# Moving four of 32 state products and a gate from VectorE to GpSimd, and D x to TensorE, in a Mamba and FFN layer

## Chip, cores and metric

One core of a Trainium2 chip. The metric is device microseconds for one launch of the program. TensorE's granted clock is at either of two levels, 1.2 and 2.4 GHz; the profile gives its mean in a stretch as a share of the higher one.

## What is computed

The input x has 8192 positions of 512 features. Two Mamba blocks work on 256 features each, one along the sequence and one against it; their outputs are added to x, a layer norm follows, then a gated FFN with integer weights, again with residual and layer norm. All arithmetic is float32. Cut to what the change touches:

```python
xc = conv(xh) + conv_b            # 4 taps along the sequence
xc = silu(xc)                     # 512 channels
dt, Bm, Cm = split(xc @ xproj_w.T)
delta = softplus(dt @ dt_w.T + dt_b)
h = h * exp(delta * A) + delta * Bm * xc      # scan, 16 states a channel
y = sum over states of h * Cm
y = y + xc * Dp
y = y * silu(z)
out = y @ out_w.T
```

## The kernel before

The sequence is cut into 16 chunks of T = 512 positions. A chunk step c has two halves (hh = 0 and 1, one for each Mamba block), and a half has 32 ticks k. The order on each engine is written out by hand: each engine's function half(c, hh) walks the 32 ticks and issues at each what the tables of ticks name. The engines share no clock; they meet at counting semaphores. A step before the first chunk (preparation of the first half) and one after the last (FFN of the last chunk) use the same code with parts left out.

**The scan.** At tick k the unit k is scanned: 32 channels with 4 groups of states on the 128 partitions and two further states, 2 x 512 elements in a row. 32 units make the 512 channels of a half. For each unit ScalarE makes the two decays in a PSUM tile dA (two buffers, L618); GpSimd, two ticks ahead (LEAD), makes delta B x into one of eight slots of states (L809, dbu_of); VectorE runs two scans in place in dA (L917); ScalarE saves their last column as carry (L603); VectorE multiplies the unit before by C, from dA into its slot of states (L927, times_c, between the two scans). ScalarE's decays for unit k wait for the product of unit k - 2, which frees its dA buffer.

**The sum.** TensorE adds the products of four units (a quad) over the state groups into a PSUM tile y (sum_y, L462 with fold; quads at ticks 5, 9, 13, ... 29, the last at tick 1 of the next half). Two quads fill y for 128 channels. VectorE then adds D x (y_skip, L901, ticks 3, 11, 19, 27), and GpSimd multiplies by silu(z) (gate_y, L816, two ticks later). TensorE's next y waits until y_skip has read the last. GpSimd may refill a slot of states only when TensorE has summed the quad that lay in it.

**The front**, for the next half, in four blocks b of 128 channels: projection X on TensorE (ticks 2, 5, 8, 11), copy on ScalarE (xh_in; for block b it waits for xc of block b - 2), four taps on ScalarE (L641, two at tick TAP_TICK and two at the next), the adds on GpSimd (conv_add, L821 and L823, ticks 6, 9, 12, 15), tanh on ScalarE and (tanh + 1) times the half on VectorE (xc_silu, L955, both at ticks 8, 10, 13, 16). The factor 0.5 of silu is folded into the weights. When all four xc are there, TensorE makes dt, B and C (P, tick 17), ScalarE copies them (tick 18), then D0 to D3 (ticks 18, 20, 23, 25) give delta: softplus by ScalarE (softplus_terms one tick later, squares two later) and VectorE (four_z one later, factors two later), GpSimd (delta_and_du, three later), and SyncE sends delta to DRAM and back, spread over partitions.

**The rest** fills the ticks between: projections Z of the gate (ticks 10, 14, 22, 30), the out projection O (ticks 6, 7), transposes T (tick 13 of the first half, 9 of the second), 24 gate and up projections G0 to G23 of the FFN (first half from tick 15, second half from tick 11; hid is finished by ScalarE and VectorE one tick later and by GpSimd, L836, two later), and the down projections W (second half, ticks 0 to 5 and 28 to 31), whose results VectorE takes in down_out (L896). All these results pass through three PSUM banks, misc. place_banks gives each job, in the order of the ticks, the bank that comes free first, and a job waits for the bank's last reader. TensorE's float32 matmul counts as two instructions in the profile.

## Time and profile before

| | |
|---|---|
| time, median of 3 runs | 4907.68 us (4904.86 to 4911.08) |
| time of the profiled execution | 4907.35 us |
| its span | 4905.6 us |
| VectorE busy | 92% |
| TensorE busy | 78% |
| GpSimd busy | 75% |
| ScalarE busy | 58% |
| DMA queues' share | 45.5% |
| granted clock, mean | 0.881 |

The busy shares are averages over the span. In a view by engine, PE is TensorE, DVE VectorE, ACT ScalarE, POOL GpSimd and SP SyncE. Ends and starts of neighbouring instructions of one engine overlap a little in the records, so the cost of an instruction in a full queue is better read from start to start than from its length.

### The profile page before, as it was taken

To read this page: it belongs to the slowest core of one execution; us is meant where nothing else is said; L and a number is where in the kernel's file an instruction comes from. 1 tells how busy PE (TensorE), PEld (TensorE's weight loads), DVE (VectorE), ACT (ScalarE), POOL (GpSimd) and SP (SyncE) were. 2 spreads that over 40 slices of the span, in tenths; PEclk is the share of its full clock that TensorE was granted. 3 is DMA by queue.
4 is the path that set the end of the run, shared out by engine and by line. 5 is a ranking of instruction groups with operands and counts; after the bars stand their busy time and mean duration, and the time that the engine had idled before them with its cause. 6 is when DMAs were issued, how large, how long until landed. Compare 5 with 4: busy or idle time off the path is not lost.

```text
span 4905.6 us, 59624 instructions
## 1 busy us (share of the span) xinstructions
PE 3812.8 (78%) x14592; PEld 2158.0 (44%) x14592; DVE 4495.9 (92%) x4653; ACT 2861.3 (58%) x6114; POOL 3675.7 (75%) x2188
## 2 busy tenths in 40 slices
PE   2346978878796887979778696987879688697878
PEld 0013535445353544535445353544535354353556
DVE  3999999999999999999999999999999999999961
ACT  3556566666556556656566656656655665655531
POOL 4777877787787778778778777778778777887731
PEclk6668989999898998989889898988989899898999
DMA  4534544554444544445454354454445454354522
GB/s 127 167 121 137 152 127 151 152 151 129 139 143 135 159 145 130 148 128 157 135 163 139 115 153 128 149 152 149 126 135 152 132 162 143 123 154 125 156 84 79
DMA packets 332329, 680.90 MB, mean 139 GB/s; under 512 B 86848, under 2 KB 88128, under 8 KB 331904
## 3 DMA queue, kind: packets, MB, share of 16 engines
q1 hardware_dynamic: 331904, 676.19, 45.5%
q8 instruction: 150, 2.46, 0.2%
q14 instruction: 275, 2.25, 0.1%
HBM read 583.58 MB, written 92.27 MB: 138 GB/s over the span
## 4 chain that ended last, share of the span: by engine, by line
DVE 42%; PE 35%; issue 13%; SPq 3%; ACT 3%; POOL 1%; DMA 1%; DVEq 1%; ACTq 0%; POOLq 0%
PE misc L462 31%; DVE dA L917 21%; DVE states L927 12%; PE y L462 4%; SPq L394 2%; DVE misc L969 1%; DVE stats L884 1%; ACT dA L618 1%; DMA gate_up_w<-gu_scratch 1%; DVE misc L962 1%; DVE zs L943 1%; DVE hid L949 1%; SPq L375 1%; DVE xc L901 1%; ACT tmp L641 1%
## 5 line engine op out<-in xcount | busy, mean ns | idle before, releaser
L809 POOL TENSOR_TENSOR states<-dd_rep,b_rep 128x1024 f32<-128x1024 f32 x1024 | 2414.2, 2376 | 538.8 <-PE y L462 511.5
L917 DVE TENSOR_TENSOR_SCAN dA<-dA,carry,states 128x512 f32<-128x512 f32 x2048 | 2595.6, 1277 | 40.2 <-ACT dA L618 29.8
L618 ACT ACTIVATE dA<-dd_rep,a_neg 128x512 f32<-128x512 f32 x2048 | 1331.2, 683 | 1167.1 <-DVE states L927 1118.4
L462 PE MATMUL misc<-xnT,gate_up_w 128*128 128x256 f32 x6144 | 1535.9, 410 | 142.6 <-DVE dd L972 76.9
L462 PEld LDWEIGHTS misc<-xnT,gate_up_w 128*128 128x128 f32 x6144 | 1248.3, 207 | 557.9 <-issue 195.0
L927 DVE TENSOR_TENSOR states<-dA,c_rep 128x1024 f32<-128x1024 f32 x1024 | 1233.6, 1205 | 0.0
L462 PE MATMUL y<-states,fold 128*32 128x512 f32 x4096 | 607.0, 718 | 715.2 <-DVE states L927 715.0
L462 PE MATMUL misc<-down_w,hid 128*128 128x512 f32 x1536 | 681.2, 595 | 13.1 <-DVE hid L949 12.7
L462 PEld LDWEIGHTS y<-states,fold 128*32 128x32 f32 x4096 | 119.6, 121 | 1077.5 <-issue 738.7
L462 PE MATMUL misc<-x_in,in_w 128*128 128x512 f32 x1024 | 517.4, 633 | 78.9 <-ACT xnT L711 42.1
L836 POOL TENSOR_TENSOR hid<-hid,up_f 128x256 f32<-128x256 f32 x384 | 279.4, 728 | 260.7 <-DVE hid L949 260.7
L462 PEld LDWEIGHTS misc<-down_w,hid 128*128 128x128 f32 x1536 | 288.0, 190 | 383.1 <-issue 377.5
L828 POOL TENSOR_TENSOR dd<-dd 128x512 f32<-128x512 f32 x128 | 162.4, 1268 | 269.5 <-DVE dd L972 269.5
L719 ACT COPY up_f<-misc 128x256 f32<-128x256 f32 x384 | 140.0, 365 | 369.3 <-PE misc L462 367.1
L821 POOL TENSOR_TENSOR tmp<-tmp 128x1024 f32<-128x1024 f32 x128 | 311.3, 2432 | 58.4 <-ACT tmp L641 58.4
L462 PEld LDWEIGHTS misc<-x_in,in_w 128*128 128x128 f32 x1024 | 197.2, 203 | 335.2 <-issue 236.1
L641 ACT ACTIVATE tmp<-xh,conv_ws 128x512 f32<-128x512 f32 x384 | 261.9, 715 | 57.3 <-POOL xh L823 57.3
L949 DVE SCALAR_TENSOR_TENSOR hid<-hid,misc 128x256 f32<-128x256 f32 x384 | 157.4, 410 | 133.8 <-ACT hid L720 133.7
L462 PE MATMUL misc<-dt_sb,dt_w 32*128 32x512 f32 x256 | 161.0, 714 | 92.7 <-DVE hid L949 85.4
L462 PE MATMUL misc<-out_w,xc 128*128 128x256 f32 x1024 | 228.4, 381 | 5.0 <-POOL xc L816 5.0
L955 DVE SCALAR_TENSOR_TENSOR xc<-xc,xh 128x512 f32<-128x512 f32 x128 | 188.6, 1474 | 30.5 <-ACT xc L650 30.5
L462 PEld LDWEIGHTS misc<-out_w,xc 128*128 128x128 f32 x1024 | 196.0, 191 | 46.2 <-issue 20.8
(62 smaller groups left out, 2891.8 us busy)
## 6 DMA issues: line engine op xcount, KB each, us to landing
dd_rep<-dd_scratch SPq DMA_DIRECT2D x4096, 64.0 KB, 2.1
gate_up_w<-gu_scratch SPq DMA_DIRECT2D x384, 512.0 KB, 4.1
dd_scratch<-dd SPq DMA_DIRECT2D x128, 512.0 KB, 5.1
b_rep<-bc_scratch SPq DMA_DIRECT2D x256, 128.0 KB, 2.9
c_rep<-bc_scratch SPq DMA_DIRECT2D x256, 128.0 KB, 2.9
x_in<-xT_dram SPq DMA_DIRECT2D x32, 512.0 KB, 5.1
res<-x_dram SPq DMA_DIRECT2D x16, 1024.0 KB, 5.5
out_dram<-xn SPq DMA_DIRECT2D x16, 1024.0 KB, 4.4
```

The costliest lines, as they stand in the source:

```text
L462: return nc.tensor.matmul(out_, lhsT, rhs, start=(k == 0), stop=(k == n - 1), skip_group_check=True)
L618: nc.scalar.activation(dA[:, k % 2, j, :], dd_rep[:, r, 0, :], ACT.Exp, scale=a_neg[:, hh, BLK * b + r, 2 * p + j:2 * p + j + 1]).then_inc ...
L641: nc.scalar.activation(tmp4[:, k, :], xh[:, b % 2, k:k + T], ACT.Identity, bias=conv_bs[:, qn, b:b + 1] if k == TAPS - 1 else 0.0, scale=c ...
L719: nc.scalar.copy(up_f[:, f24 % 2, :], misc[:, j.bank, TF:])
L809: nc.gpsimd.tensor_tensor(states[:, k % SLOTS, :, :], dd_rep[:, r, 1, :].unsqueeze(1).broadcast_to([P, 2, T]), b_rep[:, 2 * p:2 * p + 2, : ...
L821: nc.gpsimd.tensor_tensor(tmp4[:, 0:2, :], tmp4[:, 0:2, :], tmp4[:, 2:4, :], ALU.add).then_inc(s_pairs, 1)
L828: nc.gpsimd.tensor_tensor(dd[:, b % 2, 0, :], dd[:, b % 2, 0, :], dd[:, b % 2, 1, :], ALU.add).then_inc(s_delta, 1)
L836: nc.gpsimd.tensor_tensor(hid[:, f24 % FT, :], hid[:, f24 % FT, :], up_f[:, f24 % 2, :], ALU.mult).then_inc(s_hid, 1)
L917: last = nc.vector.tensor_tensor_scan(dA[:, k % 2, j, :], dA[:, k % 2, j, :], states[:, k % SLOTS, j, :], carry[:, hh, BLK * b + r, n1:n1 ...
L927: nc.vector.tensor_tensor(states[:, k % SLOTS, :, :], dA[:, k % 2, :, :], c_rep[:, 2 * p:2 * p + 2, :], ALU.mult).then_inc(s_prod, 1)
L949: nc.vector.scalar_tensor_tensor(hid[:, f24 % FT, :], hid[:, f24 % FT, :], 1.0, misc[:, j.bank, 0:TF], ALU.add, ALU.mult).then_inc(s_freed ...
L955: nc.vector.scalar_tensor_tensor(xc[:, qn, b, :], xc[:, qn, b, :], 1.0, xh[:, b % 2, 0:T], ALU.add, ALU.mult).then_inc(s_xc, 1)
```

## The change

1. POOL_UNITS = (0, 9, 16, 24): for these units VectorE's scans write to the slot of states in SBUF instead of to dA, ScalarE takes the carry there, its next decays wait for the scan and not for the product, and GpSimd multiplies the slot by C in place, at tick k + 2, behind dbu_of.
2. xc_silu is GpSimd's, one tick later than before. ScalarE adds the 1 to the tanh with an Identity activation of its own.
3. D x: VectorE builds eight diagonal matrices from D once at the start; TensorE adds D x as the first matmul of y, ahead of the sums. y_skip is gone. gate_y is VectorE's, one tick after y_skip's old one (ticks 4, 12, 20, 28), and reads y from PSUM. TensorE's next y waits for gate_y.
4. P moves from tick 17 to 18, D0 to D3 from (18, 20, 23, 25) to (19, 21, 24, 26), with what hangs on them. The list of jobs changes with it, and so do the banks: in the first half G2, G3 and G4 then share bank 0, G5 and G6 bank 1; in the second half G18, G19 and G20 share bank 2, G21 and G22 bank 0. Before, G3 and G4 shared bank 0 in the first half, G18, G19 and G20 in the second.

The d_skip and ident tiles exist already. SyncE's loads of C wait for both counts of products. The core of the diff:

```diff
 XC_TICK = (8, 10, 13, 16)
-P_TICK = 17
-D_TICK = (18, 20, 23, 25)
+P_TICK = 18
+D_TICK = (19, 21, 24, 26)
...
+POOL_UNITS = (0, 9, 16, 24)
...
+def products(u, k, by_pool):
+
+    here = sum((i in POOL_UNITS) == by_pool for i in range(k + 1))
+    return u * (len(POOL_UNITS) if by_pool else UNITS - len(POOL_UNITS)) + here
...
-            def sum_y(u, b, p, first):
+            def sum_y(u, q, b, p, first):
 
                 last_unit = 8 * b + BLK * p + BLK - 1
-                pe.wait_ge(s_prod, u * UNITS + last_unit + 1)
-                if p == 0 and not (first and b == 0):
-                    pe.wait_ge(s_skip, u * 4 + b)
+                pe.wait_ge(s_prod, products(u, last_unit, False))
+                pe.wait_ge(s_pool_prod, products(u, last_unit, True))
+                if p == 0:
+                    if not (first and b == 0):
+                        pe.wait_ge(s_gated, u * 4 + b)
+                    nc.tensor.matmul(y[:, :], d_diag[:, q, b, :], xc[:, q, b, :], start=True, stop=False,
+                                     skip_group_check=True)
                 for j in range(2):
                     for r in range(BLK):
                         slot = (8 * b + BLK * p + r) % SLOTS
-                        last = mm(y[GC * r:GC * (r + 1), :], fold[:, :], states[:, slot, j, :], 2 * p + j, N1)
+                        last = mm(y[GC * r:GC * (r + 1), :], fold[:, :], states[:, slot, j, :], 2 * p + j + 1, N1 + 1)
                 last.then_inc(s_sum, 1)
...
-                nc.scalar.copy(carry[:, q, BLK * b + r, 2 * p:2 * p + 2], dA[:, k % 2, :, T - 1]).then_inc(s_carry, 1)
+                h = states[:, k % SLOTS, :, T - 1] if k in POOL_UNITS else dA[:, k % 2, :, T - 1]
+                nc.scalar.copy(carry[:, q, BLK * b + r, 2 * p:2 * p + 2], h).then_inc(s_carry, 1)
...
+                        if (k - 2) % UNITS in POOL_UNITS:
+                            act.wait_ge(s_scan, i - 1)
+                        elif k >= 2:
+                            act.wait_ge(s_prod, products(u, k - 2, False))
+                        else:
+                            act.wait_ge(s_prod, products(u - 1, k - 2 + UNITS, False))
...
                     nc.scalar.activation(xc[:, qn, b, :], xh[:, b % 2, 0:T], ACT.Tanh).then_inc(s_xth, 1)
+                    act.wait_ge(s_xth, n + 1)
+                    nc.scalar.activation(xc[:, qn, b, :], xc[:, qn, b, :], ACT.Identity, bias=1.0).then_inc(s_xth1, 1)
...
-                def gate_y(uu, cu, q, b):
-                    pool.wait_ge(s_skip, 4 * uu + b + 1)
-                    freed(pool, MiscJob(cu, q, f"Z{b}", CH))
-                    nc.gpsimd.tensor_tensor(xc[:, q, b, :], xc[:, q, b, :], zs[:, b % 2, :], ALU.mult).then_inc(s_gated, 1)
...
+                def xc_silu(b):
+                    n = 4 * un + b
+                    pool.wait_ge(s_xth1, n + 1)
+                    nc.gpsimd.tensor_tensor(xc[:, qn, b, :], xc[:, qn, b, :], xh[:, b % 2, 0:T], ALU.mult).then_inc(s_xc, 1)
...
+                def times_c(k):
+                    b, p, r = k // 8, k // 4 % 2, k % 4
+                    if k == next(i for i in POOL_UNITS if i // 4 % 2 == p):
+                        pool.wait_ge(s_c[p], 64 * (u + 1))
+                    pool.wait_ge(s_carry, u * UNITS + k + 1)
+                    slot = states[:, k % SLOTS, :, :]
+                    nc.gpsimd.tensor_tensor(slot, slot, c_rep[:, 2 * p:2 * p + 2, :], ALU.mult).then_inc(s_pool_prod, 1)
...
+                    if "scan" in parts and k - 2 in POOL_UNITS:
+                        times_c(k - 2)
...
-                    if k == 5 and "fin" in parts:
-                        gate_y(u - 1, c - 1 + hh, qn, 3)
-                    if k in (13, 21, 29) and "scan" in parts:
-                        gate_y(u, c, hh, (k - 13) // 8)
                     if "front" in parts:
                         for b in range(4):
                             if CONV_TICK[b] == k:
                                 conv_add(b)
+                            if XC_TICK[b] + 1 == k:
+                                xc_silu(b)
                             if D_TICK[b] + 3 == k:
                                 delta_and_du(b)
...
+            for q in range(NQ):
+                for b in range(DT):
+                    nc.vector.tensor_scalar(d_diag[:, q, b, :], ident[:, :], d_skip[:, q, b:b + 1], None, ALU.mult)
...
-            def y_skip(uu, q, b):
+            def gate_y(uu, cu, q, b):
+                freed(dve, MiscJob(cu, q, f"Z{b}", CH))
                 dve.wait_ge(s_sum, uu * QUADS + 2 * b + 2)
-                nc.vector.scalar_tensor_tensor(xc[:, q, b, :], xc[:, q, b, :], d_skip[:, q, b:b + 1], y[:, :],
-                                               ALU.mult, ALU.add).then_inc(s_skip, 1)
+                nc.vector.tensor_tensor(xc[:, q, b, :], y[:, :], zs[:, b % 2, :], ALU.mult).then_inc(s_gated, 1)
...
-                    last = nc.vector.tensor_tensor_scan(dA[:, k % 2, j, :], dA[:, k % 2, j, :], states[:, k % SLOTS, j, :],
+                    h = states[:, k % SLOTS, j, :] if k in POOL_UNITS else dA[:, k % 2, j, :]
+                    last = nc.vector.tensor_tensor_scan(h, dA[:, k % 2, j, :], states[:, k % SLOTS, j, :],
                                                         carry[:, hh, BLK * b + r, n1:n1 + 1], ALU.mult, ALU.add)
...
-                def xc_silu(b):
-                    n = 4 * un + b
-                    dve.wait_ge(s_xth, n + 1)
-                    nc.vector.scalar_tensor_tensor(xc[:, qn, b, :], xc[:, qn, b, :], 1.0, xh[:, b % 2, 0:T],
-                                                   ALU.add, ALU.mult).then_inc(s_xc, 1)
...
+                    if k > 0 and "scan" in parts and k - 1 not in POOL_UNITS:
                         times_c(u, k - 1)
...
-                    if k == 3 and "fin" in parts:
-                        y_skip(u - 1, qn, 3)
-                    if k in (11, 19, 27) and "scan" in parts:
-                        y_skip(u, hh, (k - 11) // 8)
+                    if k == 4 and "fin" in parts:
+                        gate_y(u - 1, c - 1 + hh, qn, 3)
+                    if k in (12, 20, 28) and "scan" in parts:
+                        gate_y(u, c, hh, (k - 12) // 8)
...
-                            if XC_TICK[b] == k:
-                                xc_silu(b)
```

How the instructions stand now on GpSimd, first half of a chunk step, ticks 8 to 12. Each `states<-dd_rep,b_rep` is dbu_of of one unit, `tmp` and `xh` are conv_add, the four rows with var_eps to shift belong to the layer norm. Before:

```order
L809 TENSOR_TENSOR states<-dd_rep,b_rep 128x1024 x3
L821 TENSOR_TENSOR tmp<-tmp 128x1024
L823 TENSOR_TENSOR xh<-tmp 128x512
L789 TENSOR_TENSOR var_eps<-mv,eps_c 128x4
L790 TENSOR_TENSOR negm<-mv,minus_one 128x4
L792 TENSOR_TENSOR rstd<-var_eps,minus_half 128x4
L794 TENSOR_TENSOR shift<-negm,rstd 128x4
L809 TENSOR_TENSOR states<-dd_rep,b_rep 128x1024 x3
L821 TENSOR_TENSOR tmp<-tmp 128x1024
L823 TENSOR_TENSOR xh<-tmp 128x512
```

After:

```order
L838 TENSOR_TENSOR states<-dd_rep,b_rep 128x1024 x3
L852 TENSOR_TENSOR xc<-xc,xh 128x512
L845 TENSOR_TENSOR tmp<-tmp 128x1024
L847 TENSOR_TENSOR xh<-tmp 128x512
L818 TENSOR_TENSOR var_eps<-mv,eps_c 128x4
L819 TENSOR_TENSOR negm<-mv,minus_one 128x4
L821 TENSOR_TENSOR rstd<-var_eps,minus_half 128x4
L823 TENSOR_TENSOR shift<-negm,rstd 128x4
L838 TENSOR_TENSOR states<-dd_rep,b_rep 128x1024 x2
L874 TENSOR_TENSOR states<-states,c_rep 128x1024
L852 TENSOR_TENSOR xc<-xc,xh 128x512
L838 TENSOR_TENSOR states<-dd_rep,b_rep 128x1024
```

The xc of block 0 stands ahead of the adds of block 1; the product of unit 9 and the xc of block 1 stand between the dbu_of of units 13 and 14 and so ahead of the adds of block 2.

On TensorE, first half, ticks 17 to 20: `xc,xproj_w` is P, `xnT,gate_up_w` a G job, `dt_sb,dt_w` a D job. Before:

```order
L462 MATMUL misc<-xc,xproj_w 64x512 x4
L294 REGISTER_ALU
L462 MATMUL misc<-xnT,gate_up_w 128x256 x8
L290 REGISTER_ALU
L462 MATMUL misc<-dt_sb,dt_w 128x512
L531 ISA
L462 MATMUL misc<-xnT,gate_up_w 128x256 x8
L294 REGISTER_ALU
L462 MATMUL misc<-dt_sb,dt_w 128x512
```

After:

```order
L479 MATMUL misc<-xnT,gate_up_w 128x256 x8
L306 REGISTER_ALU
L526 ISA
L479 MATMUL misc<-xc,xproj_w 64x512 x4
L306 REGISTER_ALU
L302 REGISTER_ALU
L479 MATMUL misc<-dt_sb,dt_w 128x512
L306 REGISTER_ALU
L552 ISA
L479 MATMUL misc<-xnT,gate_up_w 128x256 x8
```

P stands behind the G job of tick 17, and D0 follows it with nothing between. At tick 21 of the same half y begins, and D1 now comes behind it:

```order
L484 REGISTER_ALU
L485 REGISTER_ALU
L489 MATMUL y<-xc,d_diag 128x512
L479 MATMUL y<-states,fold 32x512 x8
L479 MATMUL misc<-dt_sb,dt_w 128x512
```

The diagonal's matmul stands ahead of the eight of the quad, behind the waits for the products and for gate_y.

## Rows read from the trace of the kernel before

**Rows 1.** The page's first part: busy time and share of each engine.

```profile
PE 3812.8 (78%) x14592; PEld 2158.0 (44%) x14592; DVE 4495.9 (92%) x4653; ACT 2861.3 (58%) x6114; POOL 3675.7 (75%) x2188
```

**Rows 2.** Busy time by stretch, one chunk step of 289.7 us.

```profile
1968.00:2257.70 289.70, 237.93 (x914) 135.80 (x912) 279.56 (x291) 178.34 (x382) 229.44 (x137) 0.89 0.47 143
```

**Rows 3.** Who waited for whom, 1968 to 2258 us (total us, times, longest).

```profile
POOL states L809 <- PE y L462: 32.3, 8, 9.8
DVE xn L896 <- PE misc L462: 5.9, 3, 2.9
```

**Rows 4.** Groups by line and form: busy us, mean ns, idle before, releaser.

```profile
L917 DVE TENSOR_TENSOR_SCAN dA<-dA,carry,states 128x512 f32<-128x512 f32 x2048 | 2595.6, 1277 | 40.2 <-ACT dA L618 29.8 <-POOL states L809 8.6
L927 DVE TENSOR_TENSOR states<-dA,c_rep 128x1024 f32<-128x1024 f32 x1024 | 1233.6, 1205 | 0.0
L955 DVE SCALAR_TENSOR_TENSOR xc<-xc,xh 128x512 f32<-128x512 f32 x128 | 188.6, 1474 | 30.5 <-ACT xc L650 30.5
L901 DVE SCALAR_TENSOR_TENSOR xc<-xc,d_skip,y 128x512 f32<-128x512 f32 x128 | 92.3, 721 | 0.0
L641 ACT ACTIVATE tmp<-xh,conv_ws 128x512 f32<-128x512 f32 x384 | 261.9, 715 | 57.3 <-POOL xh L823 57.3
```

**Rows 5.** The instructions of L955: shortest, median, longest, in ns.

```profile
L955 DVE SCALAR_TENSOR_TENSOR xc<-xc,xh x128: 660/1656/2736, 33.3 to 4526.7; 128x512 f32<-128x512 f32 x128
```

**Rows 6.** VectorE in order of time: start, us, what, idle before.

```profile
2000.58 1.28 DVE L917 TENSOR_TENSOR_SCAN dA<-dA,carry,states 128x512 f32<-128x512 f32 x1
2001.77 1.21 DVE L927 TENSOR_TENSOR states<-dA,c_rep 128x1024 f32<-128x1024 f32 x1
2002.89 1.28 DVE L917 TENSOR_TENSOR_SCAN dA<-dA,carry,states 128x512 f32<-128x512 f32 x1
...
2059.59 1.28 DVE L917 TENSOR_TENSOR_SCAN dA<-dA,carry,states 128x512 f32<-128x512 f32 x1
...
2097.17 1.28 DVE L917 TENSOR_TENSOR_SCAN dA<-dA,carry,states 128x512 f32<-128x512 f32 x1
...
2205.82 1.29 DVE L917 TENSOR_TENSOR_SCAN dA<-dA,carry,states 128x512 f32<-128x512 f32 x1
...
2243.40 1.28 DVE L917 TENSOR_TENSOR_SCAN dA<-dA,carry,states 128x512 f32<-128x512 f32 x1
...
2290.28 1.28 DVE L917 TENSOR_TENSOR_SCAN dA<-dA,carry,states 128x512 f32<-128x512 f32 x1
```

**Rows 7.** TensorE in order of time.

```profile
1992.66 1.92 PE L462 MATMUL y<-states,fold 128*32 128x512 f32 x16
...
2006.67 1.88 PE L462 MATMUL misc<-x_in,in_w 128*128 128x512 f32 x4
...
2016.16 3.61 PE L462 MATMUL misc<-x_in,in_w 128*128 128x512 f32 x4 [3.01 <-ACT xnT L711]
...
2049.66 3.72 PE L462 MATMUL misc<-xnT,gate_up_w 128*128 128x256 f32 x16
...
2136.66 3.64 PE L462 MATMUL y<-states,fold 128*32 128x512 f32 x16 [10.87 <-DVE states L927]
...
2243.54 3.72 PE L462 MATMUL misc<-xnT,gate_up_w 128*128 128x256 f32 x16 [1.28 <-DVE hid L949]
```

**Rows 8.** GpSimd in order of time, second half from tick 6.

```profile
1994.70 2.36 POOL L809 TENSOR_TENSOR states<-dd_rep,b_rep 128x1024 f32<-128x1024 f32 x1 [6.91 <-PE y L462]
1997.01 2.35 POOL L821 TENSOR_TENSOR tmp<-tmp 128x1024 f32<-128x1024 f32 x1
...
2000.66 7.00 POOL L809 TENSOR_TENSOR states<-dd_rep,b_rep 128x1024 f32<-128x1024 f32 x3
...
2037.44 1.27 POOL L823 TENSOR_TENSOR xh<-tmp 128x512 f32<-128x512 f32 x1
```

**Rows 9.** VectorE in the last step, where one G job follows another.

```profile
4776.45 0.42 DVE L949 SCALAR_TENSOR_TENSOR hid<-hid,misc 128x256 f32<-128x256 f32 x1 [3.03 <-ACT hid L720]
4781.37 0.42 DVE L949 SCALAR_TENSOR_TENSOR hid<-hid,misc 128x256 f32<-128x256 f32 x1 [4.50 <-ACT hid L720]
```

More of the change, by code:

```diff
@@ L192, in mamba_pair_ffn_kernel @@
         d_skip = sb("d_skip", [P, NQ, DT])
+        d_diag = sb("d_diag", [P, NQ, DT, P])
         gate_up_w = sb("gate_up_w", [P, GU_SLOTS, 2, KD, P])
@@ L256, in mamba_pair_ffn_kernel @@
         s_prod = sem("C_times_h_done")
+        s_pool_prod = sem("C_times_h_done_by_pool")
         s_sum = sem("y_summed")
-        s_skip = sem("y_with_skip_ready")
         s_carry = sem("carry_saved")
@@ L265, in mamba_pair_ffn_kernel @@
         s_xth = sem("xc_tanh_ready")
+        s_xth1 = sem("xc_tanh_plus_one_ready")
         s_xc = sem("xc_ready")
@@ L364, in load_rows @@
             def load_rows(u, q, kind, p, first):
-                rows, loaded, used = ((b_rep, s_b, s_dbu), (c_rep, s_c, s_prod))[kind]
+                rows, loaded = ((b_rep, s_b), (c_rep, s_c))[kind]
                 src = bc_scratch[q, kind * NS:(kind + 1) * NS, :].rearrange("(m n) t -> m n t", m=MS)[:, 2 * p:2 * p + 2, :]
-                saved, last_use = count(16 * (u + 1)), count((u - 1) * UNITS + 24 + 4 * p + 4)
+                last = 24 + 4 * p + 3
+                saved, dbu = count(16 * (u + 1)), count((u - 1) * UNITS + last + 1)
+                prod, pool_prod = count(products(u - 1, last, False)), count(products(u - 1, last, True))
                 if p == 0 and kind == 0:
                     sp.wait_ge(s_bc_saved, saved)
-                if not first:
-                    sp.wait_ge(used, last_use)
+                if kind == 0 and not first:
+                    sp.wait_ge(s_dbu, dbu)
+                if kind == 1 and not first:
+                    sp.wait_ge(s_prod, prod)
+                    sp.wait_ge(s_pool_prod, pool_prod)
                 for m in range(MS):
@@ L554, in half @@
                     if k == 1 and "fin" in parts:
-                        sum_y(u - 1, 3, 1, False)
+                        sum_y(u - 1, qn, 3, 1, False)
                     if k in (5, 13, 21, 29) and "scan" in parts:
-                        sum_y(u, k // 8, 0, early(c, 1) and hh == 0)
+                        sum_y(u, hh, k // 8, 0, early(c, 1) and hh == 0)
                     if k in (9, 17, 25) and "scan" in parts:
-                        sum_y(u, k // 8 - 1, 1, False)
+                        sum_y(u, hh, k // 8 - 1, 1, False)
                     for b in range(4):
@@ L615, in exps @@
                     if not (early(c, 1) and hh == 0 and k < 2):
-                        act.wait_ge(s_prod, i - 1)
+                        if (k - 2) % UNITS in POOL_UNITS:
[4 more added lines that the diff above has]
+                            act.wait_ge(s_prod, products(u - 1, k - 2 + UNITS, False))
                     for j in range(2):
@@ L923, in times_c @@
                     b, p, r = k // 8, k // 4 % 2, k % 4
-                    if b == 0 and r == 0:
+                    if k == next(i for i in range(UNITS) if i not in POOL_UNITS and i // 4 % 2 == p):
                         dve.wait_ge(s_c[p], 64 * (uu + 1))
@@ L979, in half @@
                         times_c(u - 1, UNITS - 1)
-                    if k > 0 and "scan" in parts:
+                    if k > 0 and "scan" in parts and k - 1 not in POOL_UNITS:
                         times_c(u, k - 1)
```

## The prediction

> **What bounds the kernel now.** First the page's shares [rows 1]: VectorE is busy 92% of the span, TensorE 78%, GpSimd 75%. A share is an average, so the next view is one chunk step. A chunk step lasts 289.7 us, from a scan at 2000.58 to the same scan at 2290.28 [rows 6]; in that time VectorE is busy 279.6 us, TensorE 237.9, GpSimd 229.4, ScalarE 178.3 [rows 2]. VectorE sets the pace, with 10 us of gaps. The waits say who comes second: 5.9 us of the gaps are down_out waiting for TensorE, and GpSimd stands 32.3 us waiting for sums of y [rows 3]; that wait only shows that it is ahead, as far as its eight slots allow.
>
> TensorE in order of time has three stretches without a gap: from 2243.54, where it waits last for VectorE, through the W jobs to the O jobs of the second half; from 2016.16 to 2053.3 (the G job at 2049.66 and 3.6 more); and W at the end of the second half [rows 7]. In these VectorE's work is worth nothing and a longer TensorE is paid in full. The other 60% of the step is VectorE's.
>
> **What the change takes from VectorE.** A product costs 1.12 us from start to start (2001.77 to 2002.89) [rows 6]: 8 x 1.12 = 9.0 us a step. xc_silu has mean 1474 ns [rows 4], less 0.08 of overlap, x 8 = 11.2 us. It is that long because it runs between 660 ns and 2736 ns [rows 5], more than any other instruction of its size here; L901, which reads y from PSUM, takes 721 [rows 4]. The gate out of PSUM replaces it at the same price. Sum 20.2 us a step. The scans of the four units write to SBUF instead of PSUM; no row shows such a scan. I take 1277 ns [rows 4] as for the others; bounds are 0.1 us either way for 16 scans, 1.6 us a step, since reading or writing PSUM instead of SBUF moves the other 512-column rows by no more.
>
> The reason for the spread of L955 is a contest with GpSimd: it is VectorE's only frequent instruction with two inputs in SBUF. The Trainium skill (SBUF — State Buffer, "Who interferes with whom") says that such an instruction and a GpSimd instruction that reads SBUF exclude each other for their whole length; the trace's 660 to 2736 ns agree.
>
> **What it adds elsewhere.** GpSimd: eight products at the price of dbu_of, 7.00 us for three, 2.33 each [rows 8], 18.7 us; eight xc_silu at 1.23, the price of L823, in place of eight gates at the same. Sum 229.4 + 18.7 = 248 us. ScalarE: eight Identities at 0.7, the price of L641 [rows 4], 5.6 us. TensorE: eight diagonals; two such matmuls take 1.88 us at the full clock [rows 7], so 0.94 each, twice that at the half clock.
>
> The Trainium skill (GPSIMD Engine Reference, "Engine selection") advises VectorE for elementwise work, as GpSimd is about twice slower on two inputs. The rows agree, 2.33 against 1.12 us; whether it matters here is decided by the waits below, and it is the mechanism of the second rival.
>
> **Second half, ticks 5 to 20.** I walk from the sum of y at 1992.66 [rows 7], which the saturated TensorE sets, to the scan of unit 20 at 2059.59 [rows 6]. VectorE loses two products (2.2 us) and four xc_silu (5.6), and the tick shift moves the first D instruction and one y instruction behind unit 20 (1.2). That would be 9.0 us. Against it:
> - GpSimd. From 1994.70 to the end of the last conv_add at 2038.7 [rows 8] it has now three xc_silu (3.7) and a product (2.3) more, a gate (1.2) less, and some 3 us of waits to use up. The last conv_add ends 2 us later, ScalarE's tanh waits for it, and xc 3 is done near 2048.
> - ScalarE and TensorE. Two Identities and the later adds delay the copy of the transposes, which frees the bank, so TensorE's stretch starts near 2018.1 instead of 2016.16 [rows 7]. It has now one diagonal more (0.94) but P behind the last G: G ends 2053.3 + 1.9 + 0.9 - 3.6 = 2052.5, P 3.6 later at 2056.1. ScalarE copies it (0.6) and only then makes the decays of unit 20: scan near 2057.6.
>
> So TensorE, not GpSimd, comes last here, with 4 us to spare over xc 3, and of 9.0 us 2.0 are left. From unit 20 to unit 28 (2097.17) VectorE is ahead again: product 24 (1.1) and 0.7 us of D work that the tick shift moves past unit 28, less 0.4 of waits at the first D: 1.4. The W jobs start that much earlier and take one diagonal more: -0.94. The half gains 2.0 + 1.4 - 0.9 = 2.5 us.
>
> **First half.** The FFN starts later here, and TensorE stands idle before the sums. Removed before unit 20: three products (3.4) and four xc_silu (5.6), with 1.2 moved behind: 10.2 us. New waits: the sum at 2136.66 starts only after 10.87 us of idle and runs at the half clock, 3.64 instead of 1.92 us [rows 7]; the diagonal ahead of it is slow too (1.9) and it waits for gate_y one tick later. Projection X1 comes 1.4 us later, and the scan behind it 2.3 later than VectorE alone would be. Identity and taps together fill ScalarE in ticks 10 and 11 (about 2 us), conv_add behind product 9 and the second sum at the half clock delay the transposes and tick 14 (about 1.7). Sum 6.0: of 10.2, 4.2 are left at 2205.82. To the scan at 2243.40 [rows 6]: 1.1 + 0.7, another 0.1 in the D ticks: 6.1. From there to tick 5 of the second half TensorE runs without a gap with two diagonals: -1.9. The half gains 4.2 us.
>
> **Sum.** 2.5 + 4.2 = 6.7 us a step, 283.0 us in place of 289.7. Fifteen full steps: 100 us. The first chunk has no FFN but the same front: I take 10 us, bounded by 0 and 20. Against it stand the preparation (eight diagonals built, four Identities and a slower xc_silu in a chain with nothing beside it, about 5 us) and the last step, where G jobs that share a bank follow 4.92 us apart instead of 3.45 (4.50 against 3.03 of wait [rows 9]): three pairs more, 4.4 us. These cancel. The profiled execution took 4907.35 us, 0.3 under the median of the runs; 4907.7 - 100 = 4808.
>
> **Rivals.**
> *One: VectorE's savings arrive almost whole.* If the new waits fall into gaps that I count twice, a step loses 20.2 less 2.8 for the diagonals inside the saturated stretches: 17.4 x 15 = 260 us, 4648 us. For it: GpSimd's 248 us and TensorE's 238 + 7.5 are both under 270. Against it: TensorE's stretches are fixed. 0.10 for 4740 or less.
> *Two: the front's chain becomes the bound.* Block by block it now goes conv_add, tanh, Identity, GpSimd's product, the next copy. It decides once xc 3 is done after 2052.5, when TensorE would be ready for P; from there each us is paid twice a step. Should GpSimd be 8 us late in each half instead of 2 (its product costs, and each wait of ScalarE for it costs ScalarE's decays too), the second half is 2 us slower than before and the first gains only 1; with the diagonals the step is about 3 us longer: 4907.7 + 45 + 10 = 4960 us. For it: GpSimd has 52 us of work from tick 6 to 17 (12 dbu_of, four conv_add at 3.65, four xc_silu, a product, four hid at 0.7), VectorE about 47 in as many ticks. Against: 4 us to spare. 0.17.
> *Three: the gains are eaten exactly.* TensorE's clock falls further in the gaps before the sums, or the banks shared by D and G jobs at the same tick stop it; 6.7 us a step are few. Within 0.2%: 4900 to 4917. 0.08.
>
> **Chances and range.** My forecast, a gain between the first and the third case, 0.65. A measurement of this kernel tells changes of 0.2% (10 us). Faster 0.75, same 0.08, slower 0.17. The walk has perhaps ten waits of 1 to 2 us, each uncertain by as much; 5 us a step are 75 us, and the unseen scan adds 24. The range is 4730 to 4925.
>
> **What the profile would show.** A step of 283 us with VectorE busy about 260 and so 23 us of waits; L955 gone; GpSimd's xc and products at 1.27 and 2.35 us; GpSimd's wait for y down from 32 to under 20 us a step; VectorE waiting for ScalarE's decays, as it hardly does now, in ticks 7 to 20; TensorE with P directly ahead of D0 and ScalarE waiting for P; y rows of the diagonal at 0.94 us, the slow ones at ticks 5 and 13 of the first half. Wrong it would be if ScalarE waited long for xc_silu in xh_in (second rival), or if VectorE's scans of units 0, 9, 16, 24 were longer than 1.35 us.

## The result, and the profile after

The changed kernel takes 4856.16 us (median of 4 runs, 4847.51 to 4860.55) against 4909.38 us for the kernel before on the same chip. The ratio is 0.9891, with a 95% interval from 0.9874 to 0.9908: faster by 1.1%, about 53 us. 100 us were forecast. The profiled execution took 4847.51 us, its span is 4845.7 us.

The busy times of the whole span, from the page after, stand against [rows 1]:

```profile
PE 3846.0 (79%) x14848; PEld 2137.0 (44%) x14848; DVE 4195.8 (87%) x4405; ACT 2942.0 (61%) x6242; POOL 3935.9 (81%) x2316
```

VectorE lost 300 us of work and GpSimd took 260. The same step as in [rows 2], from the scan of tick 7 in one second half to the next, has this row in the view by windows (start and end, length, busy time of PE, PEld, VectorE, ScalarE and GpSimd, then the granted clock, the DMA share and GB/s):

```profile
1982.74:2268.93 286.19, 237.71 (x930) 132.99 (x929) 260.88 (x275) 183.66 (x390) 245.53 (x145) 0.92 0.49 144
```

286.19 us in place of 289.7: 3.5 us shorter where 6.7 were forecast. VectorE is busy 260.9 of it, as forecast (260), so it has 25 us of gaps. The waits of the step, against [rows 3], say where they went:

```profile
POOL states L838 <- PE y L479: 32.6, 9, 9.1
PE y L489 <- DVE xc L942: 29.2, 6, 14.9
DVE xn L936 <- PE misc L479: 11.5, 5, 3.2
DVE dA L959 <- ACT dA L645: 10.2, 15, 2.5
ACT xh L653 <- POOL xc L852: 2.0, 2, 1.6
```

The fourth of these in the step before the change:

```profile
DVE dA L917 <- ACT dA L618: 1.7, 4, 1.0
```

VectorE waits more for TensorE in down_out (11.5 against 5.9) and for ScalarE's decays (10.2 against 1.7 in the same step before). TensorE's diagonals wait 29.2 us for gate_y. GpSimd's wait for y, which was to fall under 20, is where it was. ScalarE's copy in xh_in waits only 2.0 us for GpSimd's xc, so the second rival, which wanted a long wait there, did not happen. The groups by line, against [rows 4] and [rows 5]:

```profile
L838 POOL TENSOR_TENSOR states<-dd_rep,b_rep 128x1024 f32<-128x1024 f32 x1024 | 2405.9, 2361 | 537.3 <-PE y L479 527.2 <-ACT carry L625 6.6 <-DMA dd_rep<-dd_scratch 2.1
L959 DVE TENSOR_TENSOR_SCAN dA<-dA,carry,states 128x512 f32<-128x512 f32 x1792 | 2264.9, 1278 | 174.5 <-ACT dA L645 173.1
L959 DVE TENSOR_TENSOR_SCAN states<-dA,carry,states 128x512 f32<-128x512 f32 x256 | 325.7, 1273 | 41.6 <-ACT dA L645 36.5 <-POOL states L838 5.1
L874 POOL TENSOR_TENSOR states<-states,c_rep 128x1024 f32<-128x1024 f32 x128 | 301.9, 2359 | 0.0
L489 PE MATMUL y<-xc,d_diag 128*128 128x512 f32 x256 | 175.1, 772 | 539.0 <-DVE xc L942 508.4 <-DVE states L969 30.6
L852 POOL TENSOR_TENSOR xc<-xc,xh 128x512 f32<-128x512 f32 x128 | 163.0, 1273 | 15.1 <-ACT xc L679 15.1
```

The durations came out as priced: the scan into SBUF 1273 ns, the product 2359, xc's 1273.

The trace is walked again by place. I took the start of each unit's first scan, counted from the start of the same step (unit 0 of the first half), as the mean of the 13 steps with all work beside them, and subtracted the same number of the kernel before. Negative is earlier. "2nd, 7" is unit 7 of the second half. The last row is the change of a whole step (291.44 us before).

| unit | after | before with new ticks | xc_silu + ticks | + products | without diagonals | after, forecast |
|---|---|---|---|---|---|---|
| 1st, 8 | +1.8 | 0.0 | +0.4 | -1.0 | +0.1 | |
| 1st, 14 | -0.8 | 0.0 | -5.1 | -3.9 | -2.6 | |
| 1st, 20 | -4.7 | -2.1 | -6.8 | -6.8 | -6.5 | -4.2 |
| 1st, 28 | -5.6 | -2.8 | -7.5 | -7.5 | -7.1 | -6.1 |
| 2nd, 7 | -2.3 | -1.8 | -6.6 | -5.0 | -3.8 | -4.2 |
| 2nd, 20 | -5.2 | -4.1 | -8.9 | -7.4 | -7.3 | -6.2 |
| 2nd, 28 | -5.8 | -4.8 | -9.1 | -8.3 | -7.9 | -7.6 |
| step | -4.4 | -4.7 | -9.0 | -8.1 | -7.3 | -6.7 |

The four columns in the middle are experiments 5, 2, 7 and 9 below. Thirteen steps at 4.4 are 57 us. Outside them the first chunk gains 4.6 and the next step 0.2, the last chunk gains 1.6 up to its last scan and loses 0.7 behind it, and the preparation loses 2.7: together the 59.9 us between the two spans. In its numbers the walk held to unit 28 of the first half (5.6 against 6.1). From there to tick 7 of the second, 3.3 us were given back where 1.9 were forecast.

### The profile page after: what moved, and what is told of

Read it like the earlier page. It is cut to its first block, busy times and chain, and to the rows that moved or that the text cites. A ratio compares the mean times of both kernels' runs of the same rounds, so it can differ in the third digit from the quotient of the medians.

```text
span 4845.7 us, 61420 instructions
## 1 busy us (share of the span) xinstructions
PE 3846.0 (79%) x14848; PEld 2137.0 (44%) x14848; DVE 4195.8 (87%) x4405; ACT 2942.0 (61%) x6242; POOL 3935.9 (81%) x2316
## 4 chain that ended last, share of the span: by engine, by line
PE 38%; DVE 21%; POOL 12%; issue 12%; ACT 8%; SPq 4%; DMA 3%; DVEq 0%; ACTq 0%; POOLq 0%
PE misc L479 32%; DVE dA L959 9%; POOL states L838 6%; DVE states L969 6%; PE y L479 5%; ACT dA L645 3%; SPq L411 2%; POOL tmp L845 2%; DMA gate_up_w<-gu_scratch 2%; PE y L489 2%; ACT tmp L668 2%; DVE stats L924 1%; POOL states L874 1%; SPq L392 1%; POOL xh L847 1%
## 5 line engine op out<-in xcount | busy, mean ns | idle before, releaser
L838 POOL TENSOR_TENSOR states<-dd_rep,b_rep 128x1024 f32<-128x1024 f32 x1024 | 2405.9, 2361 | 537.3 <-PE y L479 527.2
L959 DVE TENSOR_TENSOR_SCAN dA<-dA,carry,states 128x512 f32<-128x512 f32 x1792 | 2264.9, 1278 | 174.5 <-ACT dA L645 173.1
L479 PE MATMUL misc<-xnT,gate_up_w 128*128 128x256 f32 x6144 | 1470.5, 397 | 181.2 <-DVE dd L1008 127.5
L479 PEld LDWEIGHTS misc<-xnT,gate_up_w 128*128 128x128 f32 x6144 | 1196.6, 198 | 553.9 <-issue 248.3
L969 DVE TENSOR_TENSOR states<-dA,c_rep 128x1024 f32<-128x1024 f32 x896 | 1078.4, 1204 | 0.0
L479 PE MATMUL y<-states,fold 128*32 128x512 f32 x4096 | 561.7, 671 | 66.8 <-DVE states L969 66.8
L489 PE MATMUL y<-xc,d_diag 128*128 128x512 f32 x256 | 175.1, 772 | 539.0 <-DVE xc L942 508.4
L959 DVE TENSOR_TENSOR_SCAN states<-dA,carry,states 128x512 f32<-128x512 f32 x256 | 325.7, 1273 | 41.6 <-ACT dA L645 36.5
L845 POOL TENSOR_TENSOR tmp<-tmp 128x1024 f32<-128x1024 f32 x128 | 301.5, 2355 | 31.0 <-ACT tmp L668 30.5
L489 PEld LDWEIGHTS y<-xc,d_diag 128*128 128x128 f32 x256 | 48.5, 226 | 608.3 <-issue 575.5
L874 POOL TENSOR_TENSOR states<-states,c_rep 128x1024 f32<-128x1024 f32 x128 | 301.9, 2359 | 0.0
```

The source lines that it names most:

```text
L479: return nc.tensor.matmul(out_, lhsT, rhs, start=(k == 0), stop=(k == n - 1), skip_group_check=True)
L489: nc.tensor.matmul(y[:, :], d_diag[:, q, b, :], xc[:, q, b, :], start=True, stop=False, skip_group_check=True)
L838: nc.gpsimd.tensor_tensor(states[:, k % SLOTS, :, :], dd_rep[:, r, 1, :].unsqueeze(1).broadcast_to([P, 2, T]), b_rep[:, 2 * p:2 * p + 2, : ...
L845: nc.gpsimd.tensor_tensor(tmp4[:, 0:2, :], tmp4[:, 0:2, :], tmp4[:, 2:4, :], ALU.add).then_inc(s_pairs, 1)
L874: nc.gpsimd.tensor_tensor(slot, slot, c_rep[:, 2 * p:2 * p + 2, :], ALU.mult).then_inc(s_pool_prod, 1)
L959: last = nc.vector.tensor_tensor_scan(h, dA[:, k % 2, j, :], states[:, k % SLOTS, j, :], carry[:, hh, BLK * b + r, n1:n1 + 1], ALU.mult, A ...
```

## The experiments

All ratios are to the kernel before, with the 95% interval. A ratio of 0.01 is 49 us.

**1. The third part alone.** Diagonals and the gate on VectorE:

```
-POOL_UNITS = (0, 9, 16, 24)            +POOL_UNITS = ()
-P_TICK = 18; D_TICK = (19, 21, 24, 26) +P_TICK = 17; D_TICK = (18, 20, 23, 25)
 xc_silu on VectorE as before; sum_y, d_diag and gate_y as changed
```

> Only the third part: D x by the diagonal matmul, the gate by VectorE out of PSUM; all products and xc_silu stay with VectorE, the ticks of P and D are the old ones. VectorE does the same amount of work as before (eight instructions of 0.67 us in place of eight of 0.72). Theory A (each part is worth what it does to the stretches of TensorE without a gap): three more diagonals of 1 us lie in such stretches in a step, and the next y is freed one tick later, so a step is 3 to 5 us longer: 4950 to 4985 us, 4965. Theory B (the time follows VectorE's busy time, at the 0.19 that the change showed: 3.5 us gained of 18.7 us of busy time taken away in a step): 4907, no change. Theory C (the tick shift of P and D brought or ate the difference): says nothing here, 4907.

Measured: 4941.98 us, 1.0071 (1.0044 to 1.0098), 35 us slower; a step is 2.3 us longer. Theory A's direction, under its range; B is out. GpSimd, which has less to do, waits longer for y: 693.1 us in the span against 511.5 before.

```profile
L832 POOL TENSOR_TENSOR states<-dd_rep,b_rep 128x1024 f32<-128x1024 f32 x1024 | 2420.3, 2382 | 746.2 <-PE y L476 693.1 <-DMA dd_rep<-dd_scratch 29.5 <-DMA b_rep<-bc_scratch 23.3
```

**2. The second part alone.** xc_silu by ScalarE and GpSimd, with the new ticks; no unit in POOL_UNITS, y_skip and gate_y as before.

> Only the second part: Identity on ScalarE and xc_silu's product on GpSimd, with the new ticks of P and D; all products, D x and the gate as before. Theory A: the front's chain is longer by GpSimd's instruction, but 5.6 us leave VectorE in each half and TensorE does nothing more: 3 us a step gained, 4865. Theory B: 11.2 us of busy time x 0.19 = 2.1 us a step, 4876. Theory C: as the new ticks come with it, 4865 or less if they help, over 4900 if they hurt.

Measured: 4773.09 us, 0.9716 (0.9695 to 0.9737). 139 us faster, two and a half times what the whole change brought. A had a third of it (3 us a step, 45 in all) and B less (2.1, 32). C, that the new ticks help, is left; experiment 5 tests it.

**3. The first part alone.** Units 0, 9, 16, 24 on GpSimd, old ticks, the rest as before.

> Only the first part: the products of units 0, 9, 16 and 24 on GpSimd, old ticks, xc_silu, D x and the gate as before. Theory A: 9.0 us leave VectorE in a step, nothing is added to TensorE and little to the front's chain; with the waits left over 4 us a step remain: 4850. Theory B: 9.0 x 0.19 = 1.7 us a step, 4882. Theory C: 4907 less what B gives.

Measured: 4837.09 us, 0.9847 (0.9825 to 0.9869), 75 us faster, nearest to theory A (4850). The three runs add up to 139 + 75 - 35 = 179 us, the new ticks counted once, in the 139; together they bring 53. The gain was lost between the parts.

**4. The changed kernel with the old ticks** of P and D (the two lines of experiment 1 alone).

> The changed kernel with P at tick 17 and D at 18, 20, 23 and 25 as before the change. Theory A: P stands ahead of the last G again and waits for xc 3, so G behind it is late; but D no longer shares the tick of a G job in the first half. About 1 us a step slower than the changed kernel: 4875. Theory B: the same as the changed kernel, 4856. Theory C (the shift costs 1 to 2 us a step in the D ticks): faster, about 4830.

Measured: 4993.55 us, 1.0167 (1.0142 to 1.0192). Without the shift of P and D the change is 82 us slower than before, and 135 slower than with it. C is wrong in sign, A in size by a factor of 7. The P matmuls (xc by xproj_w) wait 71.1 us in the span for xc, and the last G job stands behind them; in the changed kernel P waits 27.2, with no G job behind it. These waits are 44 of the 135 us. By place, this kernel is level with the changed one up to unit 18 of the first half (both 2.0 us ahead of the kernel before) and at unit 20 is 1.9 us behind the kernel before, where the changed kernel is 4.7 ahead. The groups of this kernel and of the changed one:

```profile
L479 PE MATMUL misc<-xc,xproj_w 128*64 128x512 f32 x256 | 129.3, 652 | 72.3 <-POOL xc L852 71.1
```

```profile
L479 PE MATMUL misc<-xc,xproj_w 128*64 128x512 f32 x256 | 121.1, 617 | 27.2 <-POOL xc L852 27.2
```

**5. The kernel before with the new ticks**, nothing else:

```
-P_TICK = 17                 +P_TICK = 18
-D_TICK = (18, 20, 23, 25)   +D_TICK = (19, 21, 24, 26)
```

> The kernel before with P at tick 18 and D at 19, 21, 24 and 26. Theory A (the shift helps only where xc 3 is late, made by GpSimd): P waits for xc 3 hardly at all before, 0.1 to 0.5 us, so 4914 within 10. Theory G (P behind the last G lets TensorE's stretch in the second half end 3.6 us earlier, and part of the 140 us of the second part alone is this): 4860 to 4880.

Measured: 4843.93 us, 0.9859 (0.9839 to 0.9879). 69 us faster, and as much as the whole change or more. Theory A fell. G has the direction, but the gain is larger than its 30 to 50 us and does not all lie in the second half: the step falls by 4.7 us, 2.1 of them by unit 20 of the first half.

**6. Only D shifted**, P left at tick 17.

> The kernel before with D at 19, 21, 24 and 26 and P left at tick 17: half of the shift that brought 67 us (4844). Theory H (P behind the last G is what brings it: TensorE gets through the G job 3.6 us earlier, and the scan of unit 20 is 2.2 us earlier in each half): 4911, no gain here. Theory I (it is the softplus of D0 to D3, which now falls behind the scan of unit 20): 4844 to 4860.

Measured: 4895.98 us, 0.9974 (0.9961 to 0.9986): 13 us. So 56 of the 69 us come with P behind the last G job (theory H, which had no gain at all for D). The banks of some jobs change with the order of P and G2 too, and that is not separated; the rows below show the order at work. TensorE in the first half, kernel before:

```profile
2192.30 3.65 PE L462 MATMUL misc<-xc,xproj_w 128*64 128x512 f32 x8
2195.88 3.72 PE L462 MATMUL misc<-xnT,gate_up_w 128*128 128x256 f32 x16
```

The G job stands behind P. ScalarE waits 2.81 us for it to copy up, and VectorE, in order, waits for ScalarE twice, for hid and then for the decay of unit 19:

```profile
2199.71 0.37 ACT L719 COPY up_f<-misc 128x256 f32<-128x256 f32 x1 [2.81 <-PE misc L462]
2200.41 0.42 DVE L949 SCALAR_TENSOR_TENSOR hid<-hid,misc 128x256 f32<-128x256 f32 x1 [0.57 <-ACT hid L720]
2201.07 1.29 DVE L917 TENSOR_TENSOR_SCAN dA<-dA,carry,states 128x512 f32<-128x512 f32 x1 [0.25 <-ACT dA L618]
```

The same place in experiment 5, where the job comes first and neither VectorE row has a wait:

```profile
2173.32 4.68 PE L462 MATMUL misc<-xnT,gate_up_w 128*128 128x256 f32 x16
2177.93 3.65 PE L462 MATMUL misc<-xc,xproj_w 128*64 128x512 f32 x8
2180.08 0.40 DVE L949 SCALAR_TENSOR_TENSOR hid<-hid,misc 128x256 f32<-128x256 f32 x1
2180.41 1.27 DVE L917 TENSOR_TENSOR_SCAN dA<-dA,carry,states 128x512 f32<-128x512 f32 x1
```

In the mean of 13 steps the kernel of experiment 5 is 1.5 us ahead at unit 19 of the first half, that with P left in place 0.2.

**7. Without the third part:** products and xc_silu on GpSimd, new ticks, y_skip and gate_y as before.

> The changed kernel without its third part: products of units 0, 9, 16, 24 and xc_silu on GpSimd, the new ticks, but D x by VectorE and the gate by GpSimd as before. So far: the second part alone 4773, the first alone 4837, the third alone 4942 (4914 before). Theory A (the diagonals and the later gate are what costs, and the parts add up): 4773 - 77 = about 4700, 155 faster than the changed kernel. Theory D (products and xc_silu on GpSimd get in each other's way, since both delay conv_add and the sums; GpSimd would be busy near 268 us a step of 283): over 4773, about 4830.

Measured: 4789.38 us, 0.9751 (0.9729 to 0.9773). The third part costs 69 us in the changed kernel. But beside xc_silu the products bring nothing (0.9751 against 0.9716, 17 us slower, hardly more than the two intervals allow): A was right that the third part costs and wrong that the others add up; D, that they get in each other's way, has the direction, with less than its 57 us. The two parts take their gain from the same stretch, ticks 8 to 14 of the first half: alone each is 5.1 and 4.4 us ahead at unit 14, together 3.9 (the new ticks alone change nothing there).

**8. Without the first part:** xc_silu, diagonals, gate on VectorE, new ticks.

> The changed kernel with all products on VectorE: xc_silu on GpSimd, diagonals, gate on VectorE, new ticks. Parts adding up gives 4773 + 28 = 4801. Theory A: 4800, as the third part costs 28 wherever it is, and then the products that should bring 77 must cost 55 in the changed kernel. Theory E (with the third part the sums of y come late and every us taken from VectorE turns into waits; the products still bring theirs): 4930.

Measured: 4884.99 us, 0.9948 (0.993 to 0.9967). On top of experiment 2 the third part costs 114 us, more than anywhere else. Between A (4800) and E (4930): neither.

**9. The changed kernel without its diagonal matmuls**; D x is left out of y:

```
-                    nc.tensor.matmul(y[:, :], d_diag[:, q, b, :], xc[:, q, b, :], start=True, ...)
```

> The changed kernel without the eight diagonal matmuls of a step: D x is left out of y, and the gate and the wait of the next sum for it stay. Theory A (the diagonals' time in TensorE's stretches costs): 1 us in the second half and 2 us in the first, 2.8 x 15 = 42 us faster, 4814. Theory F (it is not their time but that a sum of y may start only after the gate, a tick later, and so GpSimd's slots come late): 4850, nearly as the changed kernel.

Measured: 4793.65 us, 0.9761 (0.9739 to 0.9783). The eight diagonals of a step cost 64 us by the ratios, more than theory A's 42; F is out. Between the two profiled spans it is 51 us: 38 in the 13 steps (2.9 each, 2.8 forecast), 8 in the first two chunks, 5 from the last chunk on. With the diagonals gone the kernel is where experiment 7 is. So nearly all of the third part's cost in the changed kernel goes with its matmuls: each diagonal (two instructions) lies ahead of a sum that GpSimd waits for. At tick 5 of the first half, the changed kernel (TensorE, then GpSimd; its step began at 2096.07):

```profile
2117.76 2.05 PE L489 MATMUL y<-xc,d_diag 128*128 128x512 f32 x2 [11.62 <-DVE xc L942]
2119.73 3.15 PE L479 MATMUL y<-states,fold 128*32 128x512 f32 x16
```

```profile
2123.01 2.35 POOL L838 TENSOR_TENSOR states<-dd_rep,b_rep 128x1024 f32<-128x1024 f32 x1 [5.34 <-PE y L479]
2125.32 2.34 POOL L845 TENSOR_TENSOR tmp<-tmp 128x1024 f32<-128x1024 f32 x1
```

And experiment 7, whose step began at 2067.96:

```profile
2087.74 3.53 PE L479 MATMUL y<-states,fold 128*32 128x512 f32 x16 [10.75 <-DVE states L973]
```

```profile
2091.38 2.36 POOL L836 TENSOR_TENSOR states<-dd_rep,b_rep 128x1024 f32<-128x1024 f32 x1 [1.62 <-PE y L479]
2093.69 2.37 POOL L848 TENSOR_TENSOR tmp<-tmp 128x1024 f32<-128x1024 f32 x1
```

And the kernel without diagonals, whose step began at 2072.99:

```profile
2094.35 3.64 PE L479 MATMUL y<-states,fold 128*32 128x512 f32 x16 [11.62 <-DVE xc L940]
```

```profile
2098.10 2.35 POOL L836 TENSOR_TENSOR states<-dd_rep,b_rep 128x1024 f32<-128x1024 f32 x1 [3.83 <-PE y L479]
```

From the step's start GpSimd gets its slot after 26.9 us, 25.1 without diagonals and 23.4 without the third part, and conv_add, which stands behind it, is 3.5 us late. So at this place 1.8 us are the diagonal's and 1.7 come from the later gate, for which the sum waits. Over a whole step the gate's share shrinks to 0.8 us. The granted clock during the diagonal is 0.50, 1.2 GHz, after 11.62 us of idle time (the number behind the last bracket of the row):

```profile
2117.70:2119.80 2.10, 2.04 (x6) 0.57 (x10) 2.10 (x2) 2.10 (x5) 0.00 (x0) 0.50 0.59 142
```

**10. y_skip one tick later**, on experiment 2:

```
-                    if k == 3 and "fin" in parts:         +                    if k == 4 and "fin" in parts:
-                    if k in (11, 19, 27) and ...          +                    if k in (12, 20, 28) and ...
```

> The second part alone with the new ticks (4773), and y_skip on VectorE one tick later, at ticks 4, 12, 20 and 28, where the changed kernel has its gate; the gate stays with GpSimd. No diagonal is made and no engine has more to do; y comes free for the next sum one tick later. With xc_silu on GpSimd and the new ticks the third part cost 112 us (4885 against 4773), taking the eight diagonals out of the changed kernel gave back 62. Theory F (the sums start later and GpSimd's slots come late, 47 us of wait for y in a step instead of 31; this is the other 50): 4815 to 4830. Theory A (it is all the diagonals' time on TensorE): 4773 to 4780.

Measured: 4788.95 us, 0.975 (0.9726 to 0.9774). The later release of y costs 17 us, hardly more than the two intervals allow, and not the 50 of theory F, whose wait is not there either: GpSimd waits 388.4 us for y against 489.3 in experiment 2. Theory A's upper end is passed by 9 us. That leaves some 97 of the 114 us of experiment 8 to the diagonals and to what the gate's move does to GpSimd's and VectorE's order. I did not separate these.

**11. Another unit: 20 in place of 9**, without the third part.

```
-POOL_UNITS = (0, 9, 16, 24)   +POOL_UNITS = (0, 16, 20, 24)
```

> Second part, new ticks, and products on GpSimd, of units 0, 16, 20 and 24 instead of 0, 9, 16 and 24; no third part. With 9 it was 4789, without products 4773; at the scan of unit 14 of the first half the kernel with product 9 had lost 1.1 us against the one without. Theory D (product 9 stands ahead of conv_add in the front's chain and costs; the others gain a little): 4760. Theory J (products bring nothing any more, as TensorE's stretches set both halves' second parts, whichever unit): 4775 to 4790.

Measured: 4717.97 us, 0.9601 (0.9575 to 0.9626): 196 us faster than the kernel before, about 140 faster than the changed one, and the best of all. Theory D, and more than it. Product 9 stands in the front's chain in experiment 7 (GpSimd, ScalarE and VectorE of the first half; the product, then xc's, then conv_add, on which tanh and the decay of unit 14 wait):

```profile
2115.53 2.36 POOL L877 TENSOR_TENSOR states<-states,c_rep 128x1024 f32<-128x1024 f32 x1
2125.14 0.63 ACT L675 ACTIVATE xc<-xh 128x512 f32<-128x512 f32 x1 [2.52 <-POOL xh L850]
2128.35 1.29 DVE L963 TENSOR_TENSOR_SCAN dA<-dA,carry,states 128x512 f32<-128x512 f32 x1 [2.48 <-ACT dA L643]
```

With unit 20 instead, the same two waits are 0.29 and 0.25 us:

```profile
2086.85 0.63 ACT L675 ACTIVATE xc<-xh 128x512 f32<-128x512 f32 x1 [0.29 <-POOL xh L850]
2090.06 1.29 DVE L963 TENSOR_TENSOR_SCAN dA<-dA,carry,states 128x512 f32<-128x512 f32 x1 [0.25 <-ACT dA L643]
```

At unit 14 this kernel is 6.3 us ahead of the kernel before, where experiment 7 is 3.9. These 2.4 us of the 4.5 a step are product 9's place; another 1.2 come between units 20 and 28, where VectorE no longer makes product 20.

**12. The same change of units in the changed kernel**, third part and all.

> The changed kernel with the products of units 0, 16, 20 and 24 on GpSimd instead of 0, 9, 16 and 24. Without the third part this was worth 71 us (4718 against 4789), 2.3 us of a step at the scan of unit 14 of the first half, where product 9 stands ahead of conv_add. Theory D (the flaw is that product in the front's chain, in the changed kernel too): 4856 - 71 = 4785. Theory K (in the changed kernel the diagonals hold the sums of ticks 5 and 9 there anyway, and the product costs nothing beside them): 4835 to 4856.

Measured: 4853.36 us, 0.9882 (0.986 to 0.9904). Worth 74 us without the third part, it is worth 4 with it (theory K), within the measurement. The trace shows where the gain goes. At unit 14 the kernel is 2.6 us ahead of the changed one, at unit 20 only 0.4. GpSimd is free early, and then waits for the sum of tick 13:

```profile
2152.02 2.05 PE L489 MATMUL y<-xc,d_diag 128*128 128x512 f32 x2 [14.88 <-DVE xc L942]
2154.00 3.64 PE L479 MATMUL y<-states,fold 128*32 128x512 f32 x16
```

```profile
2157.76 2.37 POOL L838 TENSOR_TENSOR states<-dd_rep,b_rep 128x1024 f32<-128x1024 f32 x1 [3.05 <-PE y L479]
```

The changed kernel has 0.81 us there in place of 3.05:

```profile
2159.81 2.36 POOL L838 TENSOR_TENSOR states<-dd_rep,b_rep 128x1024 f32<-128x1024 f32 x1 [0.81 <-PE y L479]
```

The 2.24 us won on GpSimd turn into a wait for the sum of tick 13. It starts after the gate of tick 12 and the diagonal, and both matmul groups run slow. Which of the gate and the diagonal hides the gain no run separates.

## Why the prediction was right and where it was not

The sign was right and the time within a wide range; the sum was twice too large, and its account of what earns the gain was incomplete. The sum prices the three edits and takes the shift of P and D as a help beside them. The runs show the reverse: the shift alone gives 69 us, and with the three edits on top of it the kernel is no faster: 0.9891 against 0.9859 by the runs, 4845.7 against 4844.2 us between the profiled spans. That the sign came out right is in part luck.

- **Prices.** They held: 2.36 and 1.27 on GpSimd, 1.27 for the scan into SBUF. A diagonal takes 2.05 us at 1.2 GHz where I had 1.9. At 2.4 GHz it takes 1.10, 1.03 from its start to that of the sum behind it, where I had 0.94:

```profile
2223.02 1.10 PE L489 MATMUL y<-xc,d_diag 128*128 128x512 f32 x2 [0.47 <-DVE xc L942]
2224.05 1.49 PE L479 MATMUL y<-states,fold 128*32 128x512 f32 x12
```

- **First half to unit 20: right in size, by luck.** Forecast 4.2, measured 4.7. But it has a term of 2.1 us that I did not book: P behind the last G (experiment 5). I counted that order as 3.6 us for TensorE in the second half alone. In the first half TensorE has idle time, and I took the order there for indifferent; yet ScalarE and VectorE wait in order behind a G job that P delays. In the changed kernel the shift is worth 6.6 us up to this place (experiment 4), of which I had booked 1.2 as work moved behind it. So the waits booked there (6.0 us) were too low as well; by how much is not separated.
- **From unit 28 to tick 7 of the second half: the step that failed.** I booked 1.9 us for two diagonals and nothing else. 3.3 were given back. 1.0 us of it is in experiment 5, where there is no diagonal, and 1.1 in experiment 6, where D alone is shifted: the D work moved past unit 28, which I booked as a gain of 0.7 and never as a debt. Without diagonals the give-back is 3.2, so they explain neither the difference nor the 1.9. What else is in it is only partly known: TensorE, ahead of its schedule, now waits more often for weights of the G jobs, 20.5 us in 15 waits over the span where it was 9.4 in 8; here is the one of this step. Experiment 2, with xc_silu alone, gives back 0.9, with the products added 2.4.

```profile
2235.60 3.69 PE L479 MATMUL misc<-xnT,gate_up_w 128*128 128x256 f32 x16 [0.81 <-DMA gate_up_w<-gu_scratch]
```

- **Second half: right in size.** Forecast 2.0 at unit 20, 3.4 at unit 28 and 2.5 in all; measured from tick 7 on 2.9, 3.4 and 2.1. Experiment 5 has 2.3, 3.0 and 2.9 there with none of the three edits, and experiment 4, the three edits without the shift, loses 2.1 up to unit 20. So this gain is the shift's, which the walk did count here.
- **Outside the steps.** Forecast 10 for the first chunk, against 5 for the preparation and 4.4 for the last step. Measured 4.6, 2.7 and, behind the last scan, 0.7: three errors that nearly cancel.
- **GpSimd's wait for y** was to fall as it had more to do. It falls so without the third part: 362.0 us in the span, near 22 a step, against 511.5 before. With the diagonals and the gate it is 527.2.

```profile
L836 POOL TENSOR_TENSOR states<-dd_rep,b_rep 128x1024 f32<-128x1024 f32 x1024 | 2406.4, 2362 | 373.7 <-PE y L479 362.0
```

- **The diagonals' price in time** (2.8 us a step in TensorE's stretches without a gap) came out at 2.9, but at other places. Between the changed kernel and experiment 9, 1.8 us arise by unit 8 of the first half, behind the slow diagonal of tick 5, and nothing between unit 28 and tick 7 of the second half, where 1.9 were booked; 0.8 come after unit 28 of the second half, where 0.9 were. In the whole kernel the diagonals cost 64 us, more than the change brought. The forecast summed effects; the runs show them to be alternatives. xc_silu and the products relieve the same stretch; product 9 and the late sums delay the same conv_add.
- **Rivals.** None of the three came true: not the first (17.4 us a step), not the third (no change), and the second not as a loss. The second's mechanism, a GpSimd product in the front's chain that makes ScalarE and the decays late, is real: it has 2.4 of the 4.5 us a step between experiments 7 and 11 (283.34 against 278.80), but is hidden behind the third part in the changed kernel.

The Trainium skill (Perfetto Trace Analysis, "Optimizing Scalar/DVE Operations") warns that moving work between VectorE and GpSimd might not help, as they share a port of SBUF. Here it helps: 70 us between experiments 5 and 2, and the moved instruction takes 1.27 us on GpSimd where VectorE's took 1.47. The longer dbu_of on GpSimd, 2376 ns before, falls to 2361 when VectorE has no such instruction left; it stays at 2384 and 2382 in experiments 3 and 1, where VectorE keeps it.

## What to carry to other kernels

Where engines run in an order written by hand, time each part of a change alone and in pairs: here two lines in a table of ticks were worth 69 us, and the same two lines with the three edits 53. What an edit is worth depends on what comes last at the same place once it is made, so read the places, not the busy time: 18.7 us less work for VectorE in a step bought 4.4. Before work is added ahead of a matmul group that runs on a cold clock and is waited for, count it twice and follow who waits for its end; an instruction of an off-path engine is best put where that engine waits anyway (product 20), not into the chain that feeds the next stage (product 9).

## What was unexpected in the hardware

- The diagonal runs at 1.2 GHz where TensorE has waited long for the gate, at ticks 5 and 13 of the first half: 11.62 and 14.91 us of idle before it in one step, 2.05 us in place of 1.10 (which it took after a wait of 0.47), and the 16 matmuls behind it take 3.15 and 3.64 us in place of 1.92.
- xc_silu with two inputs in SBUF takes VectorE 1474 ns in the mean before, 1376 with the products on GpSimd, and 1235 when the gate leaves GpSimd: it changes with what GpSimd does beside it. On GpSimd the same product of two tiles keeps to 1273 (1253 to 1301).
